# Raw weights in the places of their parts, w_org turned in the second batch, x loaded twice

### Which function is being tuned?

```python
q = (x @ wq.T + bq).reshape(B, S, 32, 16)          # k and v likewise
scores = einsum('bsht of q and k within one token') / sqrt(16)   # heads against heads: 32 x 32 for each token
context = (softmax(scores) @ v).reshape(B, S, 512)
x = layernorm(x + context)
coeffs = softmax((x.mean(axis=1) @ Wq.T) @ lora_keys.T / sqrt(128))   # 8 per batch
h = einsum('bsi,eir->bser', x, lora_down)
delta = einsum('be,bser,ero->bso', coeffs, h, lora_up)
out = layernorm(x + x @ W_org.T + delta)
```

### What was edited?

The raw weights get places of their own names that lie where w_hi (the four raw weights), down_lo and up_lo lie: the three raw tensors are opened and closed again ahead of w_hi, down_lo and up_lo, so the addresses are the same, and each chunk is split in its place. Each raw weight is loaded in four DMAs of 128 columns with a semaphore each; the layout of a raw chunk is then that of its turned chunk. w_org is loaded after the first k and v placements, turned in `step(1)` through ps_turn, and split there. x of each batch is loaded by a second DMA into pre1 in place of ACT's copy. lora_down and lora_up are split in halves, the first half of lora_up ahead of the first exponential on ACT but behind x_high(1, u). v_diag is zeroed earlier, and keys, gate, lora_down and lora_up are all loaded from SP's queue behind the weights.

```diff
+        with nc.sbuf_tensor("w_raw", [P, 4, C, D], F32) as w_raw_home, \
+                nc.sbuf_tensor("down_raw", [P, C, E * R], F32) as down_raw_home, \
+                nc.sbuf_tensor("up_raw", [P, M, D], F32) as up_raw_home:
+            w_raw = [w_raw_home[:, w] for w in range(4)]
+            down_raw, up_raw = down_raw_home[:], up_raw_home[:]
         w_hi = sb("w_hi", [P, 4, C, D], F32R)
+        down_lo = sb("down_lo", [P, C, E * R], F32R)
+        up_lo = sb("up_lo", [P, M, D], F32R)
...
-        w_raw = [t.rearrange("p (c i) -> p c i", c=C)
-                 for t in (flat(probs), flat(probs_T), flat(v_diag)[:, 0:C * D], flat(resid))]
-        down_raw, up_raw = w_raw[0], w_raw[1]
...
         @block.sync
-            def load_rows(target, weight, cols, loaded):
-                sp.dma_start(target[:, :, cols], weight[:, cols].rearrange("(c p) i -> p c i", p=P))\
-                    .then_inc(loaded, 16)
+            def load_weight(w, weight):
+                for c in range(C):
+                    sp.dma_start(w_raw[w][:, c, :].rearrange("p (o i) -> p o i", o=C),
+                                 weight[:, c * P:(c + 1) * P].rearrange("(o p) i -> p o i", p=P))\
+                        .then_inc(w_loaded[w][c], 16)
+            def load_pre1(b):
+                wait_if_any(sp, x1_made, at(b, U, 0))
+                sp.dma_start(pre1, x[b].rearrange("(u p) i -> p u i", p=P)).then_inc(pre1_loaded, 16)
...
             sp.dma_start(x_in[:, 0, :], x[0, 0:P]).then_inc(x0_loaded, 16)
-            load_rows(w_raw[0], wq, slice(0, D // 2), wq_first_loaded)
-            load_rows(w_raw[0], wq, slice(D // 2, D), wq_rest_loaded)
+            load_weight(0, wq)
             sp.dma_start(x_in[:, 1, :], x[0, P:]).then_inc(x_loaded, 16)
-            load_rows(w_raw[1], wk, slice(0, D), w_loaded[1])
...
+            load_weight(1, wk)
+            load_bias(0, bq)
+            load_bias(1, bk)
+            load_weight(2, wv)
+            load_bias(2, bv)
+            sp.wait_ge(x_turned, U)
+            sp.dma_start(x_in[:], x[1].rearrange("(u p) i -> p u i", p=P)).then_inc(x_loaded, 16)
             sp.dma_start(keys[:], lora_keys).then_inc(gate_loaded, 16)
             sp.dma_start(gate_raw[:], w_gate).then_inc(gate_loaded, 16)
-            sp.wait_ge(w_turned, C)
             (lora_down, four loads, as before)
+            load_pre1(0)
+            sp.dma_start(up_raw, lora_up.rearrange("e r o -> (e r) o").rearrange("(m p) o -> p m o", p=P))\
+                .then_inc(up_loaded, 16)
             sp.wait_ge(k_diag_zero, 1)
             place_k(0, 0, qk_place(0, 0, 1))
-            sp.wait_ge(x_turned, U)
-            sp.wait_ge(x_kept, 1)
-            sp.dma_start(x_in[:], x[1].rearrange("(u p) i -> p u i", p=P)).then_inc(x_loaded, 16)
             place_k(1, 1, qk_place(0, 1, 1))
             sp.wait_ge(v_diag_zero, 1)
             place_v(0, 0, 1)
+            load_weight(3, w_org)
...
             def step(b):          # SP
...
-                    sp.wait_ge(x_kept, b + 1)
...
+                load_pre1(b)
...
         @block.scalar
+            def org_high(c):
+                act.wait_ge(org_turned, c + 1)
+                nc.scalar.copy(w_hi[:, 3, c, :], ps_turn[:, c % 2, :]).then_inc(org_hi_made, 1)
             def step(b):          # ACT
...
                 seed_qk(b, 1, 0)
+                if b == 1:
+                    org_high(0)
+                    org_high(1)
                 place_rest_of_v(b - 1)
                 x_lo_for_v(b)
                 keep(b, 0, 1)
+                if b == 1:
+                    org_high(2)
+                    org_high(3)
...
-                keep_x(b)
                 x1_high(b - 1)
...
-            weights_high(11, 12, 13, 14, 15)
-            keep_x(0)
+            weights_high(11)
             act.wait_ge(down_loaded, 16 * C)
-            nc.scalar.copy(down_hi[:], down_raw).then_inc(down_hi_made, 1)
-            act.wait_ge(up_loaded, 16)
-            nc.scalar.copy(up_hi[:], up_raw).then_inc(up_hi_made, 1)
-            exponentials(0, 0)
+            down_high(0)
+            down_high(1)
             for u in range(U):
                 x_high(1, u)
+            act.wait_ge(up_loaded, 16)
+            up_high(0)
+            exponentials(0, 0)
+            up_high(1)
             exponentials(0, 1)
...
         @block.vector
+            def org_low(c):
+                dve.wait_ge(org_hi_made, c + 1)
+                nc.vector.tensor_tensor(w_lo[:, 3, c, :], ps_turn[:, c % 2, :], w_hi[:, 3, c, :].bitcast(F32),
+                                        ALU.subtract).then_inc(org_lo_made, 1)
             def step(b, before_last_low=None):          # DVE
                 turn_q(b, 0)
                 add_attention(b - 1, 0)
+                if b == 1:
+                    org_low(0)
+                    org_low(1)
                 turn_k(b, 0)
                 turn_q(b, 1)
                 normalise_x1(b - 1, 0)
+                if b == 1:
+                    org_low(2)
+                    org_low(3)
...
             turn_heads(0, 0, 1)
-            dve.wait_ge(keys_turned, 1)
-            (copy of keys_T)
-            weights_low(11, 12, 13, 14, 15)
-            turn_heads(0, 1, 1)
-            (down_lo, whole)
             (ones into v_diag)
+            (copy of keys_T)
+            weights_low(11)
+            down_low(0)
+            turn_heads(0, 1, 1)
             turn_v(0, 0, first=True)
+            down_low(1)
             (copy of gate)
             shift_scores(0, 0)
-            up_low(0)
             for u in range(U):
                 x_low(1, u)
+            up_low(0)
             turn_probs(0, 0)
...
         @block.tensor
+            def turn_org(c):
+                pe.wait_ge(w_loaded[3][c], 16)
+                if c < 2:
+                    pe.wait_ge(x_lo_made, at(1, U, c + 1))
+                else:
+                    pe.wait_ge(org_lo_made, c - 1)
+                for o in range(C):
+                    ins = nc.tensor.transpose(ps_turn[:, c % 2, o * P:(o + 1) * P],
+                                              w_raw[3][:, c, o * P:(o + 1) * P], ident[:])
+                ins.then_inc(org_turned, 1)
...
             def step(b, in_hidden=None):          # PE
                 project_qk(b, 0, 0)
+                if b == 1:
+                    turn_org(0)
+                    turn_org(1)
                 context(b - 1, 0)
                 project_qk(b, 0, 1)
                 project_qk(b, 1, 0)
+                if b == 1:
+                    turn_org(2)
+                    turn_org(3)
                 context(b - 1, 1)
...
             turn_weight(2, 3)
-            turn_weight(3, *range(C))
             project_v(0, 0, lambda c: pe.wait_ge(w_lo_made, 2 * C + c + 1))
-            pe.wait_ge(w_lo_made, 4 * C)
             scores(0, 0, first=True)
```

More of the change, by code:

```diff
@@ L72, in seq_postln_kernel @@
         eps = sb("eps", [P, 1])
+        with nc.sbuf_tensor("w_raw", [P, 4, C, D], F32) as w_raw_home, \
[3 more added lines that the diff above has]
+            down_raw, up_raw = down_raw_home[:], up_raw_home[:]
         w_hi = sb("w_hi", [P, 4, C, D], F32R)
+        down_lo = sb("down_lo", [P, C, E * R], F32R)
+        up_lo = sb("up_lo", [P, M, D], F32R)
         w_lo = sb("w_lo", [P, 4, C, D], F32R)
         down_hi = sb("down_hi", [P, C, E * R], F32R)
-        down_lo = sb("down_lo", [P, C, E * R], F32R)
         up_hi = sb("up_hi", [P, M, D], F32R)
-        up_lo = sb("up_lo", [P, M, D], F32R)
         bias = sb("bias", [P, 3, D])
@@ L145, in seq_postln_kernel @@
             "x_loaded gate_loaded down_loaded up_loaded")
-        x0_loaded, wq_first_loaded, wq_rest_loaded = sems("x0_loaded wq_first_loaded wq_rest_loaded")
+        x0_loaded, pre1_loaded = sems("x0_loaded pre1_loaded")
         bias_loaded = [sem(f"bias_loaded{n}") for n in range(3)]
-        w_loaded = [None] + [sem(f"w_loaded{n}") for n in range(1, 4)]
+        w_loaded = [[sem(f"w_loaded{w}_{c}") for c in range(C)] for w in range(4)]
+        org_turned, org_hi_made, org_lo_made = sems("org_turned org_hi_made org_lo_made")
         consts_set, ident_ready, pads_ready, k_diag_zero, v_diag_zero, ones_placed = sems(
@@ L153, in seq_postln_kernel @@
         keys_turned, keys_kept, gate_made, gate_kept = sems("keys_turned keys_kept gate_made gate_kept")
-        x_turned, x_hi_made, x_lo_made, xv_made, x_kept = sems("x_turned x_hi_made x_lo_made xv_made x_kept")
+        x_turned, x_hi_made, x_lo_made, xv_made = sems("x_turned x_hi_made x_lo_made xv_made")
         proj_made, proj_kept, biased = sems("proj_made proj_kept biased")
@@ L191, in place_v, with load_bias @@
                         .then_inc(v_placed, 16)
-            def load_rows(target, weight, cols, loaded):
-                sp.dma_start(target[:, :, cols], weight[:, cols].rearrange("(c p) i -> p c i", p=P))\
-                    .then_inc(loaded, 16)
+            def load_weight(w, weight):
```

(63 more changed lines are left out.)

### What does the profiler show before the change?

How to read it: one execution, slowest core, us unless ns; L and a number is a source line. 1 busy time by engine, 2 the same in 40 slices (tenths; PEclk the granted TensorE clock), 3 DMA queues, 4 the chain that set the end, 5 groups by cost and what they waited for, 6 DMA issues and landing times.

```text
span 213.5 us, 4668 instructions
## 1 busy us (share of the span) xinstructions
PE 194.3 (91%) x1985; PEld 162.9 (76%) x1985; DVE 147.0 (69%) x211; ACT 86.8 (41%) x158; POOL 20.8 (10%) x45
## 2 busy tenths in 40 slices
PE   2999969909999999999989999999989999999990
PEld 1888747707877799887768898878768997789890
DVE  0525899992899869345997784538997698864133
ACT  3447987325542264135721532256322631024100
POOL 8022020000011000101101000110110001120011
PEclk9999999975999999999999999999999999999999
DMA  6999934400211520011131600103114010011011
GB/s 191 341 249 360 301 69 128 88 0 0 52 28 28 106 94 3 0 49 57 45 49 28 174 0 0 52 2 98 30 25 80 23 41 12 0 52 49 0 49 49
DMA packets 12900, 16.03 MB, mean 75 GB/s; under 512 B 5576, under 2 KB 6864, under 8 KB 12880
## 3 DMA queue, kind: packets, MB, share of 16 engines
q1 hardware_dynamic: 11392, 13.12, 24.2%
q10 hardware_dynamic: 1488, 2.62, 3.7%
HBM read 9.44 MB, written 2.10 MB: 54 GB/s over the span
## 4 chain that ended last, share of the span: by engine, by line
PE 64%; DVE 18%; ACT 6%; DMA 5%; issue 2%; SPq 2%; POOL 1%; DVEq 0%; POOLq 0%; ACTq 0%
PE ps_lin L725 13%; PE ps_lin L726 12%; PE ps_lin L727 12%; PE ps_att L792 5%; PE ps_turn L725 4%; PE ps_turn L727 4%; PE ps_turn L726 4%; PE ps_att L804 4%; DVE k_T L503 4%; DMA probs<-in_L_attn_wq_dram 3%; DMA k_diag<-k_T 2%; DVE w_lo L479 2%; DVE q_T L503 2%; PE ps_turn L816 2%; SPq L182 2%
## 5 line engine op out<-in xcount | busy, mean ns | idle before, releaser
L725 PE MATMUL ps_lin<-w_hi,feat_hi 128*128 128x512 f32 (+1 forms) x96 | 40.0, 417 | 5.5 <-ACT ps_lin L343 5.5
L726 PE MATMUL ps_lin<-w_lo,feat_hi 128*128 128x512 f32 (+1 forms) x96 | 38.6, 402 | 0.0
L727 PE MATMUL ps_lin<-w_hi,feat_lo 128*128 128x512 f32 (+1 forms) x96 | 38.2, 398 | 0.0
L725 PEld LDWEIGHTS ps_lin<-w_hi,feat_hi 128*128 128x128 f32 x96 | 18.8, 196 | 11.0 <-issue 7.0
L727 PEld LDWEIGHTS ps_lin<-w_hi,feat_lo 128*128 128x128 f32 x96 | 18.6, 194 | 4.4
L726 PEld LDWEIGHTS ps_lin<-w_lo,feat_hi 128*128 128x128 f32 x96 | 18.8, 196 | 3.5
L503 DVE STREAM_TRANSPOSE q_T<-qk_tok 128x1024 f32<-128x1024 f32 x8 | 16.2, 2022 | 7.1 <-ACT qk_tok L336 7.1
L255 POOL TENSOR_TENSOR var_eps<-moments,eps 128x1 f32<-128x1 f32 x16 | 3.2, 203 | 168.8 <-DVE moments L541 164.1
L725 PE MATMUL ps_turn<-feat_hi,down_hi 128*128 128x256 f32 x64 | 18.4, 288 | 0.0
L336 ACT COPY qk_tok<-ps_lin 128x512 f32<-128x512 f32 x16 | 9.3, 583 | 21.3 <-PE ps_lin L727 21.3
L726 PE MATMUL ps_turn<-feat_lo,down_hi 128*128 128x256 f32 x64 | 17.9, 280 | 0.0
(11 more groups left out here) (104 smaller groups left out, 384.0 us busy)
## 6 DMA issues: line engine op xcount, KB each, us to landing
k_diag<-k_T SPq DMA_DIRECT2D x32, 64.0 KB, 2.4
out_dram<-tok SPq DMA_DIRECT2D x7, 256.0 KB, 2.0
v_diag<-v_T SPq DMA_DIRECT2D x26, 64.0 KB, 2.0
x_in<-_attn_hidden_states_dram SPq DMA_DIRECT2D x3, 512.0 KB, 3.8
probs<-in_L_attn_wq_dram SPq DMA_DIRECT2D x2, 512.0 KB, 5.2
probs_T<-in_L_attn_wk_dram SPq DMA_DIRECT2D x1, 1024.0 KB, 8.3
v_diag<-in_L_attn_wv_dram SPq DMA_DIRECT2D x1, 1024.0 KB, 12.5
probs<-in_L_ffn_lora_down_dram SPq DMA_DIRECT2D x4, 256.0 KB, 11.7
```

Source lines behind the costliest of these rows:

```text
L725: nc.tensor.matmul(out, left[0], right[0], start=first, stop=False, skip_group_check=seeded)
L726: nc.tensor.matmul(out, left[0], right[1], start=False, stop=False, skip_group_check=seeded)
L727: return nc.tensor.matmul(out, left[1], right[0], start=False, stop=last, skip_group_check=seeded)
```

### What were the times without the change?

| what | value |
|---|---|
| median of 3 runs | 215.07 us (214.15 to 216.27) |
| profiled execution | 215.29 us, its span 213.5 us |
| PE busy | 194.3 us (91%) |
| DVE busy | 147.0 us (69%) |
| ACT busy | 86.8 us (41%) |
| POOL busy | 20.8 us (10%) |
| largest waits of PE | 5.5 us for a seed by ACT (L343), 3.5 us for x, 2.1 us for w_lo, 1.8 us for k_diag, 1.2 us for wq |
| granted clock of PE, mean | 0.983 |

### What happened to the run time?

The edit cost 4.4% of the run time.

| what | before | changed |
|---|---|---|
| median of 4 runs each | 215.67 us | 224.62 us |
| ratio, with 95% interval | | 1.0439 (1.0391 to 1.0487) |
| span of the profiled execution | 213.5 us | 222.0 us |
| PE busy, number of its instructions | 194.3 us, 1985 | 199.0 us, 1985 |
| PE idle in the span (span less busy) | 19.2 us | 23.0 us |

The kernel became slower by 4.4%. The ratios of this document compare fast runs only, so they can differ from the quotient of two medians. The 8.5 us of span have two parts: PE is idle 3.8 us longer, and it is busy 4.7 us longer although it runs the same 1985 matmuls. The second part points to the speed of the matmuls, and the mean granted clock is lower (0.954 for 0.983).

A forecast was written before the change was run, and what follows sets the result against it. The prediction took a relay of ACT and DVE as the bound until about 48 us, then TensorE. Its terms summed as 215.1 - 1.0 + 2.1 + 0.3 = 216.5 us; it predicted 216.4 us, range 213.0 to 218.6.

The forecast's parts named there:

- Start: First batch, loading and turning of wq: only the last four slow transposes remain behind the last landing, gaining about 1 us.
- The shorter list of DVE: First batch: DVE drops four of five subtractions, 2.4 us, but not all counts, as block 0's scores wait for k_diag.
- The second batch begins 1.0 us earlier: Second batch's first projection, at 48.14 us before, begins about 1.0 us earlier; the idle gap and slow clock stay.
- w_org adds 2.1 us to TensorE in the second batch: Second batch: sixteen w_org transposes enter a PE without a gap, eight taking 1.03 us, so 2.1 us are added.
- DVE's four subtractions: Second batch: 2.4 us more on an almost full DVE may cost PE 0.3 us at the next k_diag or x1.
- Later batches: After the second batch: ACT loses its copy of x, DMA carries 0.5 MB more per batch; neither limits PE.
- The strongest way to the other side: First batch: early weight chunks and DVE's shorter list shift the whole relay by 4 us, giving 213.2 us.

### Why was the prediction wrong?

The prediction was 216.4 us, about no change; measured were 224.62 us against 215.67 us. The main cause of the loss is the new place of w_org. It acts twice. In the first batch w_org's sixteen transposes had stood where TensorE would otherwise wait, and TensorE worked 4.85 us of the 7 us from 26 to 33 us at a granted clock of 1.00. Without them it works 1.74 of the 6 us from 27 to 33 us, the granted clock falls to 0.50, the 1.2 GHz level, and the scores and the products after them run at half speed (scores 3.64 instead of 1.95 us) until about 41 us. In the second batch the same work stands where TensorE has no gap, and it delays ACT and DVE so that TensorE must wait for k_diag, the blocks of k that the last scores need, and loses its clock again. Filling the first batch's waits with 32 idle transposes brought the time to 219.65 us; leaving w_org out of the second batch brought it to 217.47 us, and both together to 215.86 us; with w_org back in the first batch and the loads in their old order it was 216.14 us.

- *Start: with one load per 128 columns of wq, four slow transposes instead of eight remain behind the last landing, which gains about 1 us.* The gain was near that, the way to it another. 0.7 us were measured (first projection of the first batch at 9.54 instead of 10.24 us), but all eight slow transposes still follow the last wait for wq and take 1.97 us (from 7.07 us; before from 7.77 us). The time comes from the waits for wq, 0.4 instead of 1.2 us in all, so pieces of 512 bytes were no hindrance there.
- *The shorter list of DVE gains little of its 2.4 us, as the first scores wait for k_diag.* This held: k_T of block 0, from which k_diag is made, starts 0.76 us earlier (26.56 for 27.32 us), and the first scores 0.79 us earlier.
- *The second batch begins 1.0 us earlier, and the idle gap and the slow clock ahead of it stay.* **This step failed.** The batch begins 3.6 us later (51.73 for 48.14 us). The prediction took TensorE's waits in the first batch as free, and looked for the clock only at the wait that was there already, ahead of the second batch. It did not ask what had kept the clock up between 26 and 33 us. It was w_org: with its transposes taken out of the kernel before, and done nowhere, that kernel became slower, 217.38 us, 1.0092 (1.0043 to 1.0140) of its time with them, and its first scores took 3.64 us too. In the changed kernel's trace the loss divides into 1.7 us for the scores, 0.8 us for the gate, 1.4 us for the values' projection of block 1 and 0.5 us between the turning of x and the second batch, less the 0.8 us gained ahead of them, which gives 3.6 us. The 0.5 us are the new order on ACT: the first exponential had its input at 41.05 us and began at 45.12 us, behind copies that wait for the turned x. The prediction saw that order and put it at nothing.
- *w_org adds 2.1 us to TensorE in the second batch.* Right: 1.03 and 1.04 us.
- *And DVE's four subtractions may cost 0.3 us more at the next wait for k_diag or x1.* **This term was far too small.** The place was right, as TensorE did wait for k_diag: 2.11 us, and the scores behind it took 2.87 instead of 1.95 us, as the mean granted clock there had fallen to 0.68. The prediction had priced DVE's 2.4 us only. It left out ACT, which runs its list in order and had two copies of w_org, which wait for TensorE's transposes, ahead of the copy of q that DVE needed (66.90 instead of 61.01 us). In all, w_org costs the second batch about 4.7 us (45.17 us with it, 40.46 us without), where 2.4 us had been forecast. With the first batch's waits filled the clock stayed up behind this wait too, and w_org then cost 2.7 us (43.55 us with it, 40.87 us without): most of what the forecast lacked is the clock again.
- *Later batches: neither ACT's saved copy of x nor the second load of x matters.* Right: the kernel is 8.36 us late at the turning of the third batch's x and 8.5 us late at the end.

The strongest way to the other side that was named, the hand-over between DVE and ACT becoming 4 us shorter, was looked for in the wrong place: after the change the two wait for TensorE (ACT is idle for 13.88 us ahead of its copies of the second batch's x), which had become the slow member.

TensorE's waits and its clock were most of the miss. The Trainium skill, page "TensorE: Matmul & The Clock Gate", section "HAM oscillation — how this bites in real kernels", describes a kernel whose bursts of matmuls are separated by waits for DMA and which is throttled back in each wait, so that the next burst starts slow. This trace agrees in kind, with shorter waits than that kernel's: behind a wait of 2.14 us for w_lo and one of 2.12 us for k_diag, the 64 scores took 3.64 us at a granted clock of 0.50.

Two runs that put w_org back into the first batch without restoring the order of the loads stayed slow (219.57 and 222.84 us). With w_org's megabyte loaded early, TensorE waited 4.4 us for the gate in one; in the other the first k_diag landed after 6.65 us instead of 2.37 us, as x and lora_up were issued 4 to 5 us later, right ahead of it. With the loads in their old order k_diag landed in 2.5 us. So the change is not undone by moving w_org alone; the loads must move with it. About 1% (0.4 to 1.8%) stays even then, and of that only the 0.5 us of ACT's order have a row that shows them.

### What carries over to other kernels?

Before work is moved off an engine's wait, ask what the wait will look like without it: work of TensorE that costs nothing because it fills a gap may be what keeps the clock at its full level, and the price of taking it out is read from the matmuls behind the gap at half speed, not from the gap. Work that is moved into a stage where TensorE has no gap costs its own time and whatever stands behind it in the lists of the other engines, so each list it enters has to be followed to the next thing that TensorE waits for. Loads that are brought forward in a queue shared with small placements need the same look.

### What did the runs show of the hardware that was not expected?

- Transposes whose result nobody uses kept the clock up: with sixteen of them (1.91 us) put into each of two waits of the first batch, the granted clock from 27 to 38 us was 1.00; without them it fell to 0.50, though three matmuls at 29.90 us had stood between the two waits.
- Single waits of about 2 us went both ways: behind 2.11 us in the second batch of the changed kernel the mean granted clock was 0.68, and behind 1.79 us at the same place, with the first batch's waits filled, it stayed at 1.00. Whether the length or chance decided is not shown.
- A kernel with less work on TensorE, ACT and DVE can be slower: the kernel before with the turning and splitting of w_org left out took 217.38 us, 1.0092 (1.0043 to 1.0140) of its time with them. Its ten times spread from 215.31 us at a mean granted clock of 0.976 to 219.23 us at 0.959.
